# Bias rows in bf16, and weights, norms, constants and a head prepared one phase earlier

**Profile.** The page is one execution under the profiler, slowest core; times in us unless marked ns, Lnnn a source line. Parts: engine busy times, 40 slices in busy tenths (PEclk is TensorE's granted clock), DMA queues, the critical chain, the costliest instruction groups (busy, mean ns, idle before and its releaser), DMA issues. The chain is left out here.

```text
span 5201.7 us, 85692 instructions
## 1 busy us (share of the span) xinstructions
PE 4534.0 (87%) x22194; PEld 2196.2 (42%) x22194; DVE 4337.5 (83%) x7543; ACT 3565.6 (69%) x7770; POOL 1501.7 (29%) x2055
## 2 busy tenths in 40 slices
PE   6888888768778999999899999998999998399998
PEld 2333333335564233333333333333333333388887
DVE  4999999966555999999999999999999997465654
ACT  4555555522443899899999999998989998344443
POOL 3666666633001011111111111111111111444432
PEclk8999999999788899999999999999999999699999
DMA  3444444420004011011101110111001100312121
GB/s 121 132 131 130 131 129 131 135 83 23 7 10 111 2 15 15 2 16 16 16 1 16 16 16 2 15 16 16 11 7 16 15 3 1 93 56 71 57 63 52
DMA packets 201609, 246.37 MB, mean 47 GB/s; under 512 B 82979, under 2 KB 112550, under 8 KB 197686
## 3 DMA queue, kind: packets, MB, share of 16 engines
q1 hardware_dynamic: 198118, 234.55, 17.8%
q10 hardware_dynamic: 3024, 6.34, 0.4%
HBM read 219.07 MB, written 21.76 MB: 46 GB/s over the span
## 5 line engine op out<-in xcount | busy, mean ns | idle before, releaser
L1445 DVE TENSOR_REDUCE a_neg_c<-a_S 128x1 f32<-128x512 f32 x4096 | 2486.8, 677 | 61.4 <-PE a_S L1491 57.5
L1429 ACT ACTIVATE a_prob<-a_B 128x512 f32<-128x512 f32 x2304 | 1347.4, 616 | 164.1 <-PE a_B L1504 156.0
L1491 PE MATMUL a_S<-a_k,a_q 96*128 96x512 bf16 x4096 | 1257.3, 390 | 213.1 <-ACT a_S L1416 159.5
L1416 ACT ACTIVATE a_S<-a_S,a_neg_c 128x512 f32<-128x512 f32 x1792 | 1214.8, 678 | 97.3 <-DVE a_neg_c L1445 91.0
L1504 PE MATMUL a_B<-a_q,a_k 99*128 99x512 bf16 x2304 | 840.1, 386 | 42.0 <-ACT a_prob L1429 18.0
L1491 PEld LDWEIGHTS a_S<-a_k,a_q 96*128 96x128 bf16 x4096 | 352.4, 99 | 997.2 <-ACT a_S L1416 689.4
L1378 POOL TENSOR_TENSOR a_kept<-a_prob,a_keep 128x128 f32<-128x128 f32 x512 | 231.0, 454 | 1871.5 <-ACT a_prob L1429 1867.4
L400 DVE TENSOR_TENSOR_SCAN m_h<-m_dA,m_h_end,m_dBx 128x512 f32<-128x512 f32 x512 | 625.0, 1261 | 33.8 <-PE m_Y L499 20.8
L253 POOL TENSOR_TENSOR m_h<-m_h,m_crep 128x1024 f32<-128x1024 f32 x256 | 602.5, 2353 | 37.8 <-POOL m_h_end L249 1.9
L499 PE MATMUL m_Y<-m_h,ident 128*128 128x512 f32 x1024 | 504.4, 627 | 100.1 <-POOL m_h L253 100.0
L340 ACT ACTIVATE m_dA<-m_dt,m_a_neg 128x512 f32<-128x512 f32 x512 | 334.7, 713 | 220.4 <-DVE m_h L400 217.1
(11 more groups left out here) (327 smaller groups left out, 6221.8 us busy)
## 6 DMA issues: line engine op xcount, KB each, us to landing
m_brep<-bc_states SPq DMA_DIRECT2D x256, 256.0 KB, 3.2
m_crep<-bc_states SPq DMA_DIRECT2D x256, 256.0 KB, 3.2
x_cw<-expert_weights SPq DMA_DIRECT2D x128, 256.0 KB, 3.2
parts<-p_parts SPq DMA_DIRECT2D x48, 256.0 KB, 2.5
a_q<-parts SPq DMA_DIRECT2D x96, 128.0 KB, 6.2
a_k<-parts SPq DMA_DIRECT2D x96, 128.0 KB, 6.9
X<-in_L_attn_x SPq DMA_DIRECT2D x4, 1024.0 KB, 10.9
tail_x<-in_x_tiles SPq DMA_DIRECT2D x8, 512.0 KB, 3.9
```

The lines of the kernel that those rows point to most:

```text
L1416: nc.scalar.activation(ps, ps, ACT.Exp, bias=neg_c[:, b, i, c:c + 1], accum_out=sums_c[:, b, i, c:c + 1]).then_inc(low_summed, 1)
L1429: nc.scalar.activation(prob[:, x % RING], ring_bank("block", x)[:], ACT.Exp).then_inc(prob_ready, 1)
L1445: nc.vector.tensor_reduce(neg_c[:, b, i, c:c + 1], S[S_BANK[x]][:], AX.X, ALU.max, negate=True).then_inc(unit_max, 1)
L1491: nc.tensor.matmul(S[S_BANK[x]][:], q[0:QK_ROWS, b, i * P:(i + 1) * P], k[0:QK_ROWS, b, c * KC:(c + 1) * KC], start=True, stop=True).then_ ...
```

**Starting point.**

| | before |
|---|---|
| time, median of 3 runs | 5207.12 us (5206.3 to 5209.12) |
| profiled execution: its own time | 5203.4 us |
| profiled execution: span | 5201.7 us |
| TensorE busy (87%) | 4534.0 us |
| VectorE busy (83%) | 4337.5 us |
| ScalarE busy (69%) | 3565.6 us |
| GpSimd busy (29%) | 1501.7 us |
| mean granted TensorE clock | 0.957 |

**Task.**

```python
# end of layer 1 (state-space layer): its feed-forward ("tail")
h = _ln(h + x, ln1_w, ln1_b)
f = h @ ffn_w1.T + ffn_b1
f = where(f >= 0, f, 0.01 * f)
f = f @ ffn_w2.T + ffn_b2
out = _ln(f + h, ln2_w, ln2_b)

# layer 2: ternary feed-forward ("bit"), hidden width 1024
def _quantize(W):
    gamma = mean(abs(W))
    return clip(round(W / (gamma + EPS)), -1.0, 1.0)
out = relu(x @ _quantize(W1).T + b1) @ _quantize(W2).T + b2

# layer 3: attention, 16 heads of 16
q = x @ Wq.T + bq;  k = x @ Wk.T + bk;  v = x @ Wv.T + bv
p = softmax(q @ k.T / sqrt(s)) * triu
z = p @ v
```

**Patch.** A bias of the down products and of `v` was a float32 row, added by a product of a row of ones with it. It now arrives three times, one copy on each of three partitions; GpSimd splits it into three bf16 parts at the start of the phase, and one bf16 product of three rows adds it. The ternary weights are made in the tail phase, the two first norms of the ternary phase and of the projections in the phase ahead of each, as separate objects on VectorE with their powers on GpSimd. Attention's persistent tiles are allocated ahead of the projections: their constants are written by GpSimd at the start of the projections, and head 0 is loaded there in two pieces, seven chunks in step 6 and the last chunk after the last store. Semaphores that now start further on are incremented at the start of the phase.

```diff
+class BiasRows:
+    def make(self, pool, bias):
+        tt, (high, mid, low) = self.nc.gpsimd.tensor_tensor, self.part
+        own = Order(pool, self.own)
+        own.done(self.nc.gpsimd.memset(self.ones[:], 1.0))
+        own.done(self.nc.gpsimd.tensor_copy(high[:], bias[:]))
+        own.done(tt(self.rest[:], bias[:], high[:], ALU.subtract))
+        own.done(self.nc.gpsimd.tensor_copy(mid[:], self.rest[:]))
+        own.done(tt(low[:], self.rest[:], mid[:], ALU.subtract))
+        for k, part in enumerate(self.part):
+            own.done(tt(part[:], part[:], self.ident[0:SPLIT, k:k + 1].broadcast_to([SPLIT, DM]), ALU.mult))
+        own.done(tt(self.rows[:], high[:], mid[:], ALU.add))
+        tt(self.rows[:], self.rows[:], low[:], ALU.add).then_inc(self.ready, 1)
+        own.close(self.OPS)
+
+    def add(self, out, stop=True):
+        return self.nc.tensor.matmul(out, self.ones[:], self.rows[:], start=False, stop=stop)
+
+class FirstNorm:
+    def begin(self, dve):
+        for c in range(2):
+            self.norms[c].begin(Order(dve, self.order[c]), lambda t: self.X[:, tok(c, t), :])
+    def power(self, pool, half):
+        for c in range(2):
+            self.norms[c].power(pool, half, 0)
+    def scale(self, dve):
+        for c in range(2):
+            self.norms[c].scale(dve, 0, lambda t: self.n[:, c, t, :], lambda t: self.X[:, tok(c, t), :]
+                                ).then_inc(self.done, 1)
...
 # feed_forward, GpSimd
                 wait_past(pool, w_ready, N_LOADS)
+                bias.make(pool, b2)
...
+                def first_power(c, b):
+                    if isinstance(c, int) and c == NCH - 1:
+                        first.power(pool, half)
...
 # feed_forward, ScalarE, tail only, stage (OUT, sizes)
+                def sizes(c, b):
+                    if isinstance(c, int) and c == 0:
+                        act.wait_ge(fetched, 16 * len(next_tiles))
+                        for q, w in enumerate(bit_w):
+                            wait_past(act, abs_ready, q)
+                            nc.scalar.activation(below[:], w[:].rearrange("p k e -> p (k e)"), ACT.Abs,
+                                                 accum_out=gamma[:, q:q + 1]).then_inc(abs_ready, 1)
...
 # feed_forward, VectorE
+                def ternary_weights(c, b):
+                    if isinstance(c, int) and c == 1:
+                        dve.wait_ge(sum_ready, 1)
...
+                    elif isinstance(c, int) and c in (4, 5):
...
+                def first_norm(c, b):
+                    if isinstance(c, int) and c == NCH - 1:
+                        dve.wait_ge(f_used, 3)
+                        first.begin(dve)
+                        first.scale(dve)
...
                 if tail:
                     staged(dve, [(IN, in_begin), (OUT, out_begin), (IN, in_scale), (OUT, out_scale),
-                                 (DOWN, mid_begin), (UP, leak), (DOWN, mid_scale)])
+                                 (DOWN, first_norm), (DOWN, mid_begin), (UP, leak), (DOWN, mid_scale),
+                                 (OUT, ternary_weights)])
                 else:
                     staged(dve, [(IN, in_begin), (OUT, out_begin), (UP, low_h), (IN, in_scale), (OUT, out_scale),
-                                 (UP, low_f)])
+                                 (DOWN, first_norm), (UP, low_f)])
...
 # feed_forward, TensorE
-                if not tail:
-                    pe.wait_ge(abs_ready, 2)
-                    nc.tensor.matmul(bank[TB][:, 0:2], ones[:], gamma[:], start=True, stop=True).then_inc(sum_ready, 1)
-                    pe.wait_ge(q_ready, 1)
+                pe.wait_ge(bias.ready, 1)
...
-                        nc.tensor.matmul(out[:, 0:DM], ones[0:1, :], b2[:], start=False,
-                                         stop=True).then_inc(down_ready, 1)
+                        bias.add(out[:, 0:DM]).then_inc(down_ready, 1)
...
 # project, SyncE
+                def first_head(c, b):
+                    if isinstance(c, int) and c == NCH - 2:
+                        sp.wait_ge(stored[0], NCH // 2 * STORES)
+                        sp.wait_ge(stored[1], (NCH // 2 - 1) * STORES)
+                        load_head(sp, q, k, parts_dram, 0, 0, slice(0, (NCH - 1) * CH), head_loaded)
+                staged(sp, [(0, store), (1, lambda c, b: None), (0, first_head)])
                 for b in range(2):
                     sp.wait_ge(stored[b], NCH // 2 * STORES)
+                load_head(sp, q, k, parts_dram, 0, 0, slice((NCH - 1) * CH, T), head_loaded)
+                sp.wait_ge(head_loaded, 16 * 4 * len(SLOTS))
...
 # project, GpSimd, ahead of its stages
+                bias.make(pool, v_b)
+                own = Order(pool, held_own)
+                for tile, value in ((vh[:], 0.0), (k[QK_ROWS:, :, :], 1.0), (zeros[:], 0.0), (neg3[:], 0.0),
+                                    (sums_c[:], 0.0), (neg_c[:], 0.0), (lone[:], 0.0)):
+                    own.done(nc.gpsimd.memset(tile, value))
...
 # project, TensorE
-                        nc.tensor.matmul(out, ones[:], v_b[:], start=False, stop=True).then_inc(v_ps, 1)
+                        bias.add(out).then_inc(v_ps, 1)
...
 # attend
-                load(0, 0)
                 load(1, 1)
```

More of the change, by code:

```diff
@@ L616, in ffn_shapes, with __init__, sb @@
 def ffn_shapes(hidden):
-    return [("w1", [P, KD, hidden]), ("w2", [P, hidden // P, DM]), ("b1", [P, hidden // P]), ("b2", [1, DM])]
+    return [("w1", [P, KD, hidden]), ("w2", [P, hidden // P, DM]), ("b1", [P, hidden // P]), ("b2", [SPLIT, DM])]
+class BiasRows:
+    OPS = 9
+    def __init__(self, nc, ctx, sem, name, ident):
+        def sb(part, dt):
+            return ctx.enter_context(nc.sbuf_tensor(f"{name}_bias_{part}", [SPLIT, DM], dt))
+        self.nc, self.ident = nc, ident
+        self.part = [sb(part, BF16) for part in ("high", "mid", "low")]
+        self.rest, self.rows = sb("rest", F32), sb("rows", BF16)
+        self.ones = ctx.enter_context(nc.sbuf_tensor(f"{name}_bias_ones", [SPLIT, P], BF16))
+        self.own, self.ready = sem(f"{name}_bias_own"), sem(f"{name}_bias_ready")
+    def make(self, pool, bias):
[13 more added lines that the diff above has]
+        return self.nc.tensor.matmul(out, self.ones[:], self.rows[:], start=False, stop=stop)
@@ new lines, with __init__ @@
+class FirstNorm:
+    def __init__(self, nc, ctx, sem, name, eps, n, X):
+        self.norms = [Norm(nc, ctx, sem, f"{name}_first{c}", eps) for c in range(2)]
+        self.order = [sem(f"{name}_first_order{c}") for c in range(2)]
+        self.done, self.n, self.X = sem(f"{name}_first_done"), n, X
+    def begin(self, dve):
[8 more added lines that the diff above has]
+                                ).then_inc(self.done, 1)
@@ L623, in fetch, with feed_forward @@
         sp.dma_start(tile[:], a[src]).then_inc(fetched, 16)
-def feed_forward(nc, sem, X, ident, a, name, hidden, tail, own_tiles, next_tiles):
+def feed_forward(nc, sem, X, ident, a, name, hidden, tail, own_tiles, next_tiles, n, next_n, bit_hidden, ternary):
     NM = hidden // P
@@ L638, in feed_forward @@
         w1, w2, b1, b2 = (tile for tile, _ in own_tiles)
-        ones = sb("ones", [P, P])
         half = sb("half", [P, TPC])
-        n = sb("n", [P, 2, TPC, DM])
+        bias = BiasRows(nc, ctx, sem, name, ident)
         if tail:
@@ L645, in feed_forward @@
         else:
-            w1_t, w2_t = sb("w1_t", [P, KD, hidden], F32R), sb("w2_t", [P, NM, DM], F32R)
+            w1_t, w2_t = ternary
             hT_part = {x: sb(f"hT_{x}", [P, 2, KD, CH], F32R) for x in ("high", "low")}
@@ L653, in feed_forward @@
         norm_out = Norm(nc, ctx, sem, f"{name}_out", LN_EPS)
+        first = FirstNorm(nc, ctx, sem, name, LN_EPS, next_n, X)
         if tail:
@@ L673, in feed_forward @@
         fetched = sig("fetched")
+        if not tail:
+            for signal in (n_ready, norm_in.var_ready, norm_in.rstd_ready):
+                nc.sync.sem_inc(signal, 2)
+            nc.sync.sem_inc(v_in, 2 * Norm.ORDERS)
         loads = own_tiles + [(in_w, "tail_in_w"), (in_b, "tail_in_b"), (mid_w, "tail_mid_w"), (mid_b, "tail_mid_b")
@@ L699, in _, with in_power @@
                 nc.gpsimd.memset(half[:], -0.5).then_inc(const_ready, 1)
-                nc.gpsimd.memset(ones[:], 1.0).then_inc(const_ready, 1)
-                pool.wait_ge(const_ready, 2)
+                if tail:
+                    nc.gpsimd.memset(ones[:], 1.0).then_inc(const_ready, 1)
+                pool.wait_ge(const_ready, 2 if tail else 1)
                 wait_past(pool, w_ready, N_LOADS)
+                bias.make(pool, b2)
+                def in_power(c, b):
+                    if tail or before(c, 2):
+                        norm_in.power(pool, half, c)
+                def first_power(c, b):
+                    if isinstance(c, int) and c == NCH - 1:
+                        first.power(pool, half)
                 def mid(c, b):
@@ L711, in mid @@
```

(97 more changed lines are left out.)

52 lines of the change are left out of this document (17 added, 35 removed).

**Effect.** The changed kernel takes 5164.89 us, median of 4 runs (5157.9 to 5172.45), against 5206.71 us (5204.57 to 5209.12) for the kernel before. The profiled execution took 5161.75 us, its span is 5160.0 us.

The account below looks back on a forecast made before the run. TensorE was taken to bound steady dense phases, a barrier and one engine's preparation the gaps. Sum -26 -13 -11 +4 +2 +7 +2 +2 -11 +8, stated as -34 us, gives 5173 us; 5150 to 5192 us 8 times in 10.

Parts of the forecast that it names:

- Bias rows: Dense phases: 0.4 us won 96 times, 26 us in the two feed-forwards and up to 13 us in the projections.
- The caution on the projections: Projections: VectorE has little slack there, so the bf16 bias rows win up to 13 us.
- Making the row: Ten dependent GpSimd operations, about 6 us; costs about 4 us at the tail's start, about 2 us in the projections.
- Start of the ternary phase: Ternary phase: first transposes, 17.3 us after its start, then wait only for the bias row, about 6 us; 11 us won.
- Two first norms put ahead of the last chunk's norm: About 7 us of VectorE at phase ends: adds about 7 us in the tail, 2 us in the ternary phase.
- Sizes and bounds of the weights in the tail: Tail feed-forward: weight sizes and bounds add 2 us there.
- Attention: Attention starts about 11 us earlier without constants and head 0's transfers; head 0's last piece adds 8 us ending the projections.
- The way to a slower kernel that was feared: Added work at ends and starts costs double, TensorE's clock is lower in more of the ternary phase: 5220 us; chance 0.03.

**Why the prediction was right.**

The time fell by 41.8 us where 34 us was forecast, to 5164.89 us against 5173 us, and inside the range of 5150 to 5192 us. The main cause of the measured gain is the bias row in bf16, one product with three rows in place of a float32 product with one: with it alone in the kernel before, the kernel took 5172.51 us against 5204.84 us, 32 us faster. From the start of the tail feed-forward to attention's first scores that row alone is worth 30.8 us and the whole change 37.3 us, so all the moved work together adds only 6.5 us.

The prediction had this mechanism, and which work would come back as a wait, but that its sum came so near is partly luck. Its terms add up to -36 us and not to the -34 us that it states. Of the measured 41.8 us, 4.3 us lie in the state-space scan, whose code is the same in both kernels. And several terms missed by 2 to 5 us, some up and some down. One by one:

- Bias rows, forecast 39 us. A row costs TensorE 0.21 us in place of 0.63 us at full clock. With the rows alone, TensorE's stretch from a phase's first transposes to its last product fell by 11.9 us in the tail, 17.7 us in the ternary phase and 14.5 us in the projections, 44.1 us together. The forecast was 13 us for each phase: the ternary phase was mis-sized by some 4 us. Its rows themselves, measured one by one, gave some 14.4 us; the other 3.3 us are in unchanged products, and go with less time at the lower level of the clock (35.6 us in place of 44.9 us). The caution on the projections was needless: VectorE waited 2.2 us per chunk there before, and with the rows alone still 0.6 us.
- Making the row, forecast 6 us at the starts of the tail and of the projections. With the rows alone it was 4.1 and 4.0 us, and 2.2 us in the ternary phase, where TensorE's totals then wait for the row. Not in the forecast: from TensorE's last product to the next phase it was 1.3 us longer in the tail and 1.7 us in the projections. The work that follows TensorE's last product did not get faster, which would explain it; no run isolates it. That is how 44.1 us become 30.8 us.
- Start of the ternary phase, forecast 11 us won: 11.1 us, with first transposes 6.3 us after the start and not 17.4 us. This start is now set by the making of the row, taken as 6 us: with the ternary weights moved but the float32 row kept, the transposes came after 4.7 us.
- Two first norms put ahead of the last chunk's norm, forecast 7 us lost in the tail and 2 us in the ternary phase: 6.6 and 1.2 us. The forecast did not ask what they bring. Without them the kernel took 5164.94 us, the same as with them: they cost 7.8 us at the two ends, save 2.4 us at each of the two starts, because the bias row is made there anyway, and 1.6 us in the rest of the projections.
- Sizes and bounds of the weights in the tail, forecast 2 us: 4.2 us, with TensorE waiting 3.0 us for VectorE's bound and slower products behind it.
- Not in the forecast: a ternary weight on VectorE and a multiplication and an addition on GpSimd slow each other down. Side by side the weight took 4.3 us and the two 7.6 us together, in place of 2.35 and 4.7 us. With the weights alone moved into the tail, its end, from TensorE's last product on, grew by 2.6 us for that.
- Attention, forecast 11 us won and 8 us lost: 14.6 us won (first scores 2.7 us after its start and not 17.3 us) and 13.5 us lost at the end of the projections (16.8 us from the last product to attention in place of 3.3 us). Both were mis-sized. The start had waited for the last of head 0's transfers, which landed 5 us after the constants. The end has the last piece's 8 us, but also the last chunk's stores, after which the last piece could be issued only 7.3 us later, as the head's first piece was still in the DMA engines; with that piece smaller and issued 11 us earlier it was 2.3 us, and the projections were 5 us shorter. Of a move of 14.6 us, 1.1 us is left.
- The way to a slower kernel that was feared, more time at the lower clock in the ternary phase, did not come: over TensorE's stretch there the granted clock averages 0.91 in place of 0.89. It fell in the tail instead, from 0.98 to 0.95.

So the direction and the size of the sum were right, while the parts that moved work into an earlier phase nearly paid for themselves: ternary weights alone 13.9 us won and 6.7 us lost, attention's part alone 14.5 us won and 10.3 us lost, first norms about zero. Taken alone the parts sum to 41.5 us (30.8, 7.2 and 4.2 us for the row, the weights and attention's part, less 0.7 us for the norms), and the whole gives 37.3 us. The difference lies in three places. At the start of the ternary phase the row's making takes the place of the other work (parts 12.9 us, whole 11.1 us). At the end of the projections the loss is 13.5 us and not 12.1 us. And in the tail TensorE's stretch gains 5.4 us and not 7.8 us, while the loss at the phase's end is 9.2 us and not 10.4 us.

**What to carry to other kernels.**

A product that adds a bias row need not be cheap for having one row: here it cost TensorE 0.63 us in float32, more than the 0.46 us of a float32 product with 128 rows and as many columns. Three bf16 rows in one product carried the same bias for 0.21 us, a third of the price, and in a phase that TensorE paces each saved part of a microsecond counts. Before moving preparation into the phase ahead, look for the engine that is idle there at that moment and up to the phase's end: in this kernel, work put in front of the last chunk's chain, beside an engine that reads the same memory, or into the DMA engines ahead of the last stores came back as a wait. And ask what will set the start once the work is gone; here a new instruction chain of 6 us stood there, and took most of what the moved norms could give.

**What the runs showed of the hardware that was not expected.**

A VectorE `scalar_tensor_tensor` of 128x2048 with two SBUF inputs took 2.35 us alone and 4.32 us beside GpSimd's multiplication and addition of 128x1024, which went from 2.34 us each to 3.33 and 4.28 us; both engines were slowed, in each of the kernels that put them together. Stores of 256 KB, which landed in 2.6 us in the kernel before, took 7.7 us (median) when 12 transfers of 112 KB had been issued just ahead of them. The code of the state-space scan, the same in all these kernels, ended up to 6 us apart from one profile to another, and that from attention's first scores to the end differed by up to 5 us.
